# First attention: the probabilities are moved in 4 transfers a group instead of 16, TensorE turns one row in eight instead of one in four, and the first loads are issued earlier

### What does this kernel compute?

```python
q, k, v = split_heads(x @ Wq), split_heads(x @ Wkv[:, :1024]), split_heads(x @ Wkv[:, 1024:])   # x: layer norm of the input
scores = q @ k.T * 64 ** -0.5 + rel_emb[bucket(key - query)]     # 1024 x 1024 for each sequence and head
probs = softmax(scores)
out = concat_heads(probs @ v) @ Wo + bo
```

### Which lines change?

- TensorE turns the first head's row in every fourth step instead of every second, and two of the four rows of the last group; VectorE turns all others, 222 rows instead of 192.
- VectorE's turn reads its input with a step of four elements (`k j q`) where it read 32 elements in a row (`k q j`). A partition of `flat` then holds blocks for four neighbouring partitions of `probsT`, and a group is moved in 4 transfers that each write all 128 partitions, where 16 transfers wrote 32 partitions each.
- The one-hot matrix lies on 128 partitions by 512 columns instead of 32 by 2048, the bias row's four products use 32 partitions each, and ScalarE copies the bias row out of PSUM in place of VectorE, between the square roots of the layer norm.
- The weights of the first pair of heads are loaded before the bias row is stored, and the first table right after it, both in the layer norm's block. ScalarE's table for the exponential is loaded at the head of the attention.

```diff
-        self.emb = held.enter_context(nc.sbuf_tensor("emb", [BUCKETS, L0_HEADS], FP32))
-        self.onehot = held.enter_context(nc.sbuf_tensor("onehot", [BUCKETS, 2 * SEQ], FP32))
+        self.emb = held.enter_context(nc.sbuf_tensor("emb", [self.CHUNKS * BUCKETS, L0_HEADS], FP32))
+        self.onehot = held.enter_context(nc.sbuf_tensor("onehot", [self.CHUNKS * BUCKETS, BANK], FP32))
...
     def sync(self, sp):
+        S, a = self.S, self.a
         for b in range(BATCH):
-            sp.dma_start(self.S.X[:, b * TPB:(b + 1) * TPB, :],
-                         self.x[b, :, :].rearrange("(i p) d -> p i d", p=P)).then_inc(self.got_x[b], 16)
-        sp.dma_start(self.onehot[:, :], self.bucket_onehot).then_inc(self.got_emb, 16)
-        sp.dma_start(self.emb[:, :], self.rel_emb).then_inc(self.got_emb, 16)
-        sp.wait_ge(self.vec_copied, 4)
-        sp.dma_start(self.S.bias_vec, self.bias_row[:, :]).then_inc(self.vec_stored, 16)
+            sp.dma_start(S.X[:, b * TPB:(b + 1) * TPB, :],
+                         a["L0_attn_x"][b, :, :].rearrange("(i p) d -> p i d", p=P)).then_inc(self.got_x[b], 16)
+        sp.dma_start(self.onehot[:, :], a["bucket_onehot"]).then_inc(self.got_emb, 16)
+        for c in range(self.CHUNKS):
+            sp.dma_start(self.emb[c * BUCKETS:(c + 1) * BUCKETS, :], a["L0_attn_rel_emb"]).then_inc(self.got_emb, 16)
+        S.load_weights(sp, 0)
+        sp.wait_ge(self.vec_copied, self.CHUNKS)
+        sp.dma_start(S.bias_vec, self.bias_row[:, :]).then_inc(self.vec_stored, 16)
         sp.wait_ge(self.vec_stored, 16)
-
+        S.load_tables(sp, 0)
...
-        pe.wait_ge(self.got_emb, 32)
-        for c in range(4):
-            pe.matmul(self.bias_ps[:, c, :], self.emb[:, :], self.onehot[:, c * BANK:(c + 1) * BANK],
+        pe.wait_ge(self.got_emb, 16 + 16 * self.CHUNKS)
+        for c in range(self.CHUNKS):
+            rows = slice(c * BUCKETS, (c + 1) * BUCKETS)
+            pe.matmul(self.bias_ps[:, c, :], self.emb[rows, :], self.onehot[rows, :],
                       start=True, stop=True).then_inc(self.vec_ready, 1)
...
-    def vector(self, dve):
-        for c in range(4):
-            dve.wait_ge(self.vec_ready, c + 1)
-            dve.tensor_copy(self.bias_row[:, c * BANK:(c + 1) * BANK], self.bias_ps[:, c, :]).then_inc(self.vec_copied, 1)
+    def after_root(self, act, g):
+        if g < 2:
+            for c in range(2 * g, 2 * g + 2):
+                act.wait_ge(self.vec_ready, c + 1)
+                act.activation(self.bias_row[:, c * BANK:(c + 1) * BANK], self.bias_ps[:, c, :],
+                               ACT.Copy).then_inc(self.vec_copied, 1)
...
+                other.after_root(act, g)
...
-    FLAT_ROWS = 3
+    TURN_EVERY = 4
+    LAST_BY_PE = ((STEPS - PER_GROUP, 0), (STEPS - 1, 1),)
...
-    def flat_rows(m, h):
-        return FLAT_ROWS * (m // 2) + (h if m % 2 == 0 else 1 + h + 1)
+    def by_pe(m, h):
+        return (m % TURN_EVERY == 0 and h == 0) or (m, h) in LAST_BY_PE
+    FIRST_FLAT = 0
+    def place(m, h):
+        return 2 * h + m % PER_GROUP
+    ROWS = [(m, h) for m in range(STEPS) for h in range(2)]
+    PE_ROW = {row: n for n, row in enumerate(row for row in ROWS if by_pe(*row))}
+    FLAT_ROW = {row: n for n, row in enumerate(row for row in ROWS if not by_pe(*row))}
...
-        flat = held.enter_context(nc.sbuf_tensor("flat", [P, FLAT_RING, QUADS, FLAT_ROWS, PER_QUAD], FP32))
+        flat = held.enter_context(nc.sbuf_tensor("flat", [P, FLAT_RING, QUADS, 2 * PER_GROUP, PER_QUAD], FP32))
...
             def move(G):
-                sp.wait_ge(flat_turned, FLAT_ROWS * (G + 1))
+                steps = range(PER_GROUP * G, PER_GROUP * (G + 1))
+                sp.wait_ge(flat_turned, max(FLAT_ROW[row] for row in FLAT_ROW if row[0] in steps) + 1)
                 if G >= GROUP_RING:
                     sp.wait_ge(pv_done, G - GROUP_RING + 1)
+                places = [place(*row) for row in FLAT_ROW if row[0] in steps]
+                lo, hi = min(places), max(places) + 1
                 for src in range(QUADS):
-                    for dst in range(QUADS):
-                        sp.dma_start(probsT[dst * BLOCK:(dst + 1) * BLOCK, G % GROUP_RING, src, 1:4, :],
-                                     flat[src * BLOCK:(src + 1) * BLOCK, G % FLAT_RING, dst, :, :]).then_inc(moved[G % 2], 16)
-            load(sp, 0)
+                    sp.dma_start(probsT[:, G % GROUP_RING, src, lo:hi, :],
+                                 flat[src * BLOCK:(src + 1) * BLOCK, G % FLAT_RING, :, lo - FIRST_FLAT:hi - FIRST_FLAT, :]
+                                 ).then_inc(moved[G % 2], 16)
             sp.dma_start(bo_rows[:, :], bo.partition_broadcast(P)).then_inc(bo_in, 16)
             sp.dma_start(wo[:, :, :], Wo.rearrange("(a p) n -> p a n", p=P)).then_inc(S.wo_in, 16)
-            load(sp, 1)
+            S.load_weights(sp, 1)
+            S.load_tables(sp, 1)
...
-            def turn_probs(m):
-                pe.wait_ge(probs_scaled, 2 * m + 1)
-                if m >= PER_GROUP:
-                    pe.wait_ge(turned_copied, m // PER_GROUP)
+            def turn_probs(m, h):
+                pe.wait_ge(probs_scaled, 2 * m + h + 1)
+                if PE_ROW[m, h] > 0:
+                    pe.wait_ge(turned_copied, PE_ROW[m, h])
                 for kb in range(KB):
-                    last = pe.transpose(turned[:, kb * P:(kb + 1) * P], probs[:, m % RING, 0, kb * P:(kb + 1) * P],
+                    last = pe.transpose(turned[:, kb * P:(kb + 1) * P], probs[:, m % RING, h, kb * P:(kb + 1) * P],
                                         S.ident[:, :])
...
-                    pe.wait_ge(turned_copied, G + 1)
-                    pe.wait_ge(moved[G % 2], 256 * (G // 2 + 1))
+                    last_step = PER_GROUP * G + PER_GROUP - 1
+                    pe.wait_ge(turned_copied, max(PE_ROW[row] for row in PE_ROW if row[0] <= last_step) + 1)
+                    pe.wait_ge(moved[G % 2], 64 * (G // 2 + 1))
...
-                if m % PER_GROUP == 0:
-                    turn_probs(m)
+                if by_pe(m, 0):
+                    turn_probs(m, 0)
...
+                if by_pe(m, 1):
+                    turn_probs(m, 1)
...
-                if s == 0 and G >= FLAT_RING:
-                    dve.wait_ge(moved[G % 2], 256 * (G // 2))
-                dve.transpose(flat[:, G % FLAT_RING, :, 2 * h + s - 1, :].rearrange("p q (k j) -> p q k j", j=BLOCK),
-                              probs[:, m % RING, h, :].rearrange("p (k q j) -> p q k j", q=QUADS, j=BLOCK)).then_inc(flat_turned, 1)
+                if s == 0 and ((m, 0) not in FLAT_ROW or h == 0) and G >= FLAT_RING:
+                    dve.wait_ge(moved[G % 2], 64 * (G // 2))
+                dve.transpose(flat[:, G % FLAT_RING, :, place(m, h) - FIRST_FLAT, :].rearrange("p q (k j) -> p q k j", j=BLOCK),
+                              probs[:, m % RING, h, :].rearrange("p (k j q) -> p q k j", q=QUADS, j=BLOCK)).then_inc(flat_turned, 1)
...
-                if (m + 1) % PER_GROUP == 1:
+                if (m + 1, 0) in FLAT_ROW:
                     turn_flat(m + 1, 0)
                 if m + LOOK < STEPS:
                     invert_sum(m + LOOK, 1)
-                if m + 1 < STEPS:
+                if (m + 1, 1) in FLAT_ROW:
                     turn_flat(m + 1, 1)
...
+            act.preload_act_table_set("exp_and_others")
...
-    return (bucket[None, :] == np.arange(BUCKETS)[:, None]).astype(np.float32)
+    rows = (bucket[None, :] == np.arange(BUCKETS)[:, None]).astype(np.float32)
+    return np.concatenate(np.split(rows, 2 * SEQ // BANK, axis=1), axis=0)
```

More of the change, by code:

```diff
@@ L55, in before_group @@
         pass
+    def after_root(self, act, g):
+        pass
     def vector(self, dve):
@@ L60, with __init__ @@
 class Constants(Beside):
-    def __init__(self, nc, S, held, x, rel_emb, bucket_onehot):
-        self.S, self.x, self.rel_emb, self.bucket_onehot = S, x, rel_emb, bucket_onehot
+    CHUNKS = 4
+    def __init__(self, nc, S, held, a):
+        self.S, self.a = S, a
         sem = nc.alloc_semaphore
@@ L196, in bias_attention @@
     sem = nc.alloc_semaphore
-    weights_in, tables_in = [sem(f"w_in{i}") for i in range(2)], [sem(f"table_in{i}") for i in range(2)]
+    weights_in, tables_in, W, table = S.weights_in, S.tables_in, S.w_qkv, S.table
     projected, proj_copied = sem("projected"), sem("proj_copied")
@@ L205, in bias_attention @@
     bo_in, bo_added = sem("bo_in"), sem("bo_added")
-    def flat_rows(m, h):
-        return FLAT_ROWS * (m // 2) + (h if m % 2 == 0 else 1 + h + 1)
+    def by_pe(m, h):
[6 more added lines that the diff above has]
+    FLAT_ROW = {row: n for n, row in enumerate(row for row in ROWS if not by_pe(*row))}
     with ExitStack() as held:
-        W = held.enter_context(nc.sbuf_tensor("w_qkv", [P, 2, 3, P], FP32))
-        table = held.enter_context(nc.sbuf_tensor("bias_table", [P, 2, 2, TABLE_W], FP32))
```

(34 more changed lines are left out.)

### What does the profiler show before the change?

The page is one execution under the profiler, slowest core; times in us unless marked ns, Lnnn a source line. Parts: engine busy times, 40 slices in busy tenths (PEclk is TensorE's granted clock), DMA queues, the critical chain, the costliest instruction groups (busy, mean ns, idle before and its releaser), DMA issues. The chain is left out here.

```text
span 1323.9 us, 20879 instructions
## 1 busy us (share of the span) xinstructions
PE 1171.0 (88%) x7014; PEld 704.6 (53%) x7014; DVE 964.3 (73%) x2117; ACT 650.6 (49%) x1294; POOL 600.9 (45%) x349
## 2 busy tenths in 40 slices
PE   6799999999999999999997599999589998786475
PEld 2345555555555555555454456666456666665344
DVE  3788788888888788887885354444557778856996
ACT  2666566666666566656653122222257777222221
POOL 1776676777677676766774000000033453201243
PEclk9999999999999999999998689999679999896697
DMA  5466676766767667676656100000100000100000
GB/s 152 119 145 151 175 183 159 185 171 174 184 158 185 165 173 185 158 182 177 151 145 152 48 13 12 25 12 13 33 19 2 1 3 1 50 33 0 0 8 24
DMA packets 80698, 129.93 MB, mean 98 GB/s; under 512 B 23350, under 2 KB 46486, under 8 KB 80550
## 3 DMA queue, kind: packets, MB, share of 16 engines
q1 hardware_dynamic: 69366, 115.69, 34.1%
q10 hardware_dynamic: 11232, 12.98, 4.0%
HBM read 26.70 MB, written 1.23 MB: 21 GB/s over the span
## 5 line engine op out<-in xcount | busy, mean ns | idle before, releaser
L443 POOL TENSOR_TENSOR probs<-probs,row_inv 128x1024 f32<-128x1024 f32 x256 | 479.5, 1894 | 201.1 <-DVE row_inv L397 201.1
L451 ACT ACTIVATE probs<-probs,neg_max 128x1024 f32<-128x1024 f32 x256 | 293.6, 1148 | 258.6 <-DVE neg_max L393 258.6
L393 DVE CUSTOM_DVE_ANT_0 probs<-scores,bias_table 128x1024 f32<-128x1024 f32 x256 | 300.9, 1210 | 27.3 <-PE scores L283 26.3
L283 PE MATMUL scores<-kT,qT 64*128 64x512 f32 x1024 | 256.1, 619 | 15.7 <-DVE neg_max L393 15.4
L349 PE MATMUL out_ps<-probsT,v 128*64 128x256 f32 x2048 | 252.4, 389 | 15.3 <-issue 8.2
L403 DVE STREAM_TRANSPOSE flat<-probs 128x1024 f32<-128x1024 f32 x192 | 234.0, 1230 | 18.9 <-DMA probsT<-flat 12.2
L349 PEld LDWEIGHTS out_ps<-probsT,v 128*64 128x64 f32 x2048 | 139.3, 138 | 165.0 <-issue 84.1
L283 PEld LDWEIGHTS scores<-kT,qT 64*128 64x128 f32 x1024 | 88.7, 187 | 133.6 <-issue 71.0
L561 PE MATMUL hidden_ps<-XT,w 128*128 128x512 f32 x256 | 118.4, 606 | 0.5 <-DVE hidden L631 0.5
L756 POOL TENSOR_TENSOR l_probs_n<-l_probs,l_inv 128x1024 f32<-128x1024 f32 x32 | 60.6, 1894 | 104.5 <-DVE l_inv L882 104.5
L593 ACT ACTIVATE silu<-hidden_ps 128x512 f32<-128x512 f32 x64 | 38.2, 597 | 128.9 <-PE hidden_ps L561 128.9
(11 more groups left out here) (269 smaller groups left out, 1497.7 us busy)
## 6 DMA issues: line engine op xcount, KB each, us to landing
probsT<-flat SPq DMA_DIRECT2D x1024, 96.0 KB, 2.2
bias_table<-bias_vec ACTq DMA_DIRECT2D x60, 192.0 KB, 3.5
bias_table<-bias_vec SPq DMA_DIRECT2D x4, 960.0 KB, 8.1
w<-in_L_ffn_w SPq DMA_DIRECT2D x16, 128.0 KB, 2.1
X<-in_L_attn_x SPq DMA_DIRECT2D x2, 512.0 KB, 5.5
w2s<-in_L_ffn_w SPq DMA_DIRECT2D x8, 128.0 KB, 2.2
slotT<-rank_dram SPq DMA_DIRECT2D x2, 512.0 KB
out<-X SPq DMA_DIRECT2D x4, 256.0 KB, 2.3
```

Source lines behind the costliest of these rows:

```text
L283: last = pe.matmul(scores[:, h, half * BANK:(half + 1) * BANK], qT[h * DH:(h + 1) * DH, b, t * P:(t + 1) * P], kT[h * DH:(h + 1) * DH, b, ...
L393: dve.tensor_tensor_reduce(probs[:, m % RING, h, :], scores[:, h, :], table[:, parity, h, t * P:t * P + SEQ], -1.0, 3e38, ALU.add, ALU.min ...
L443: pool.tensor_tensor(probs[:, m % RING, h, :], probs[:, m % RING, h, :], inv[:, m % RING, h:h + 1].broadcast_to([P, SEQ]), ALU.mult).then_ ...
L451: act.activation(probs[:, m % RING, h, :], probs[:, m % RING, h, :], ACT.Exp, bias=neg_max[:, m % RING, h:h + 1], scale=-1.0, accum_out=su ...
```

### How fast was the old version?

| | before |
|---|---|
| time, median of 3 runs | 1321.8 us (1321.2 to 1323.83) |
| the profiled execution: its own time, its span | 1325.75 us, 1323.9 us |
| TensorE, VectorE, ScalarE, GpSimd busy, of the span | 1171.0, 964.3, 650.6, 600.9 us |
| between 40 and 680 us: TensorE and VectorE busy, of 640 us | 626.37 and 533.04 us |
| between 40 and 680 us: granted TensorE clock, share of the DMA engines | 1.00, 0.66 |
| between 60 and 660 us: scalings by GpSimd, two a step | 226 |
| turns by VectorE in the whole kernel | 192, 234.0 us in all, 1230 ns each |
| turns by TensorE in the whole kernel (8 matrices a turn) | 64, 70.0 us in all |
| transfers from `flat` to `probsT` | 1024 of 96.0 KB, 2.2 us each from issue to landing |

### Did it help?

The kernel now needs 10.5% more time.

| | before | after |
|---|---|---|
| time, median of 4 runs | 1321.59 us (1321.2 to 1323.83) | 1460.22 us (1459.89 to 1465.07) |
| ratio to before, 95% interval | | 1.1054 [1.1027, 1.108] |
| span of the profiled execution | 1323.9 us | 1458.7 us |
| first bias addition begins at | 32.87 us | 27.88 us |
| the steps: from there to the start of the last bias addition | 676.9 us (to 709.78) | 827.5 us (to 855.41) |

The last three lines are read from the timelines. The kernel became 10.5% slower, although the start and the end of the attention gained 5.0 and 11.7 us: the steps lost 150.6 us. Together that is 133.9 us, and the spans differ by 134.8.

What follows compares the result with a forecast made beforehand. The prediction took TensorE to set the attention's pace, busy 626.37 of 640 us. Savings of 20 us in the steps, 11 at the end and 1 at the start sum to 32, giving 1290 us (1277 to 1306).

Steps and rivals of the forecast that it cites:

- as tight as TensorE: Attention steps: with 30 more turns of 1.23 us, VectorE would take about 40.7 us for eight steps, against TensorE's 40.8.
- the way to the other side: VectorE's turn: reading with a step of 16 bytes might double its 1.23 us and make the kernel slower; chance 1 in 8.
- The sum itself: VectorE in eight attention steps: 4.92 us per two-turn step plus the output's additions, about 40.7 us, where 42.5 were taken.
- The price of that way: If VectorE's turn doubled: 222 turns add about 270 us to the then bounding engine, kernel some 1560 us; chance 1 in 8.
- The 20 us in the steps: Attention steps: taking 30 of 64 turns from TensorE saves at most 28 us, of which 20 were counted.
- the 21.24 us of four: Time four attention steps take, beside which the prediction set the at most 28 us from 30 fewer TensorE turns.
- The end: End of the attention: four transfers a group and two rows less in the last should give back about 11 us.
- The start: Start of the attention: weights load earlier, removing TensorE's 3.86 us wait, but the bias row still bounds it; 1 us.

### Why was the prediction wrong?

Forecast were 1290 us (1277 to 1306), faster with a chance of 0.84; 1460.22 us were measured, where the kernel before took 1321.59.

**The main cause.** The prediction let VectorE's turn keep its 1.23 us. It took 2.07, because the change makes it read every fourth float32 instead of 32 neighbours. With the contiguous read put back alone, and all else of the change left in, the turn took 1.23 us and the kernel 1331.62 us; with the new read alone in the kernel before, 2.08 us and 1448.78 us (one run). Both mix up the keys and stand for their times alone. On the same chip the kernel before took 1324.94 us, so of the 10.5% loss the read makes up some 10 (1.1054 / 1.0048 = 1.100).

**The step that failed.** "VectorE gets 30 more turns of 1.23 us and becomes as tight as TensorE." The changed read was seen, but stood only as the way to the other side, with a chance of 1 in 8. No row of the kernel before showed a VectorE read with such a step, so the profile gave no ground for so low a chance. The engine that took on the work had room for the added turns and not for a dearer one: before the change VectorE was busy for 533 of 640 us. VectorE instead of TensorE then set the pace, with 6.58 us for a step with two turns where 4.92 were counted.

The sum itself was too high for the old turn: its 40.7 us of VectorE for eight steps are what eight times 4.92 and two additions to the output of 0.65 come to, but in two of eight steps VectorE has one turn only, which leaves about 38. With contiguous reads and half of the moves left out VectorE was busy for 181.89 of 200 us beside TensorE's 198.23, so at 1.23 us a turn it is not as tight as TensorE. This error was on the safe side.

**The price of that way** was given as some 1560 us, from a doubled turn. The turn became 1.68 times as long (2071 to 1230 ns): 222 turns at 0.84 us more are 187 us, not 270, and the 30 additional turns add another 37 at 1.23. Of these 224 us the steps show 150.6; most of the rest filled time in which VectorE had stood idle, 113.7 us of the steps before and 54.3 after.

The Trainium skill, page "SBUF — State Buffer", section "Door 1: The DMA port swizzle", says that an SBUF line of 16 bytes needs at least two accesses for full bandwidth. The runs agree: with steps of one, two, three and four float32 a turn took 1.23, 1.23, 1.61 and 2.07 us. The same paragraph goes on that one may stride four float32 for free; that does not hold here, where a step of four is the dearest of those measured.

**The 20 us in the steps** were not to be had either, for a reason that the prediction left out. It took the transfers to be held by their issue alone and never counted the bytes. VectorE's extra turns must be moved: 1.75 MB for two steps on average instead of 1.5. With contiguous reads VectorE waited 42.3 us in all for buffers that the moves still held, and the steps took 698.2 us, 21 more than the 676.9 before the change. With half of the moves left out, they took 653.2 us, 24 less than before, and the kernel 1283.27 us. With TensorE turning every second step again, contiguous reads and all moves in 4 transfers a group, the steps took 667.9 us and the kernel 1299.82 us, and none of the 12.2 us is left for which turns waited for moves in the kernel before. In neither of these two do moves hold up VectorE by more than 1.4 us; between them lie 14.8 us of steps. So the exchange of turns was worth about 15 us where 20 were counted, the other 9 of the 24 came without it, and the transfers took back all of it. (The most that 30 turns of 0.93 us can give, 28 us, is over all steps; the prediction set it beside the 21.24 us of four.)

**The end** was right: 11 us forecast, 11.7 measured (34.1 to 22.4 us from the last bias addition on). TensorE's two waits for the last groups, 5.27 and 4.84 us, fell to 0.79 and 0.56, and the products behind them from 5.55 and 5.36 to 3.67 us each. The slow turn is not the reason: with the new read alone and the old 16 transfers the end took 31.7 us, and with the contiguous read put back 22.9.

**The start** was right in kind and too small: 1 us forecast, 5.0 measured. The bias row was taken to hold it as before, but its products on four groups of 32 partitions ran beside each other, 1.90 us instead of 7.00, and the row was stored from 12.54 instead of 16.50 us on. How much each part of the earlier start gave was not measured apart.

### What carries over to other kernels?

A new access pattern on an engine that is nearly full is a new price, not the old one: where no row shows that pattern, measure one such instruction first. And when work goes from an engine that delivers in place to one whose results must be moved, count the bytes per period against what the transfers carried before; a shorter issue does not make them lighter (72 engine-us for each MB in 4 transfers a group, 62 in 16). Here the parts that paid (4 transfers a group, the earlier start, the shorter end) did so without the other split of the turns, 1299.82 against 1325.51 us on the same chip, but they were measured with a contiguous read, whose keys the 4 transfers put on the wrong partitions; whether they can be had with the right keys was not tried.

### What did the runs show of the hardware?

- VectorE's 32 x 32 turn of 1024 float32 on 128 partitions took 1230, 1232, 1614 and 2071 ns with read steps of 4, 8, 12 and 16 bytes. A step of 8 bytes cost nothing; the extra time of 12 bytes, 385 ns, is close to half that of 16 bytes, 842. Longer steps were not measured.
- Fewer and larger transfers were not lighter for the DMA engines. With 115.12 MB in transfers over 128 partitions the queue's packets took 39.9% of 16 engines over 1299.5 us, 72 engine-us for each MB; with 115.69 MB in transfers over 32 partitions 34.1% over 1323.9 us, 62 for each MB (the queue's other loads, nearly the same in both, included). Why is not settled; a packet's time may hold waiting behind others.
- Four products on 32 partitions each, which lay on one group of partitions before and on four after, took 1.90 us instead of 7.00, 3.7 times less.
